# A two-stage RWKV and expert layer: attention result kept in SBUF, MLP split 24/8 in unequal groups

### Which function is being tuned?

```python
xn = layernorm(x)
# attention branch
k, v = mix(xn, time_mix_k) @ Wk.T, mix(xn, time_mix_v) @ Wv.T     # mix with the token before
rwkv = sigmoid(mix(xn, time_mix_r) @ Wr.T) * wkv(k, v)            # wkv: a scan over tokens
s = rwkv @ Wo.T
# feed-forward branch
q = xn @ Wq.T                                                     # product keys: 4 heads, top 8 of 16384
scores, idx = top_pairs(q, keys)                                  # 32 experts per token
w = silu(dot(xn, down_embed[idx])) * softmax(scores)
experts = sum(w * up_embed[idx])
mlp = (silu(xn @ Wg.T) * (xn @ Wu.T)) @ Wd.T                      # inner width 4096
out = x + s * silu(mlp + experts)
```

### What was edited?

The attention result stays in SBUF (`rw_all`, written in place by the sigmoid and the final product of each step), and its store, its reload and the DRAM scratch are gone. The MLP is split 24 blocks in stage 1 and 8 in stage 2, and stage 1's blocks form groups of 8, 4, 3, 3, 3 and 3. Their hidden values and down weights share regions of the arena with other things over time; group 0 keeps its hidden values where the sums `ya` will lie. A group's down products are placed between the next group's first block's units, four token tiles ahead of each; units are dealt to the 32 steps by their cost in multiplies. VectorE adds the second half of the sums itself, where TensorE did it by an identity product. Weight loads rotate over five buffers, later four, instead of six, each issued by itself.

```diff
-GP = 5
-NGRP = 4
+GROUPS = (8, 4, 3, 3, 3, 3)
-NGU = 6
+NGU = 5
...
     for grp in range(NGRP):
-        order += [("mlp", GP * grp + c, b) for c in range(GP) for b in range(NB)]
-        order += [("down", grp, t) for t in range(NT)]
+        for c in range(GROUPS[grp]):
+            for b in range(NB):
+                if grp and c == 0:
+                    order += [("down", grp - 1, t) for t in range(4 * b, 4 * b + 4)]
+                order.append(("mlp", FIRST[grp] + c, b))
+    order += [("down", NGRP - 1, t) for t in range(NT)]
...
+    cost = [0]
+    for what, i, j in order:
+        cost.append(cost[-1] + (16 if what == "mlp" else 2 * GROUPS[i] + (i > 0)))
+
+    step_at = [0]
+    for u0, u1, n1 in ((0, 16, at["down", 1, NT - 1] + 1), (16, 24, at["down", 3, NT - 1] + 1), (24, 32, NUN)):
+        n0 = step_at[-1]
+        for u in range(u0, u1):
+            goal = cost[n0] + (cost[n1] - cost[n0]) * (u + 1 - u0) / (u1 - u0)
+            step_at.append(min(range(n0, n1 + 1), key=lambda n: abs(cost[n] - goal)))
...
     def units(u):
-        return range(9 * u // 2, 9 * (u + 1) // 2)
+        return range(step_at[u], step_at[u + 1])
+
+    def gu_buf(c):
+        return c % NGU if c < 2 * FIRST[2] else (c - 4) % 4
...
         def load_gu(c):
-            e.dma_start(out=gu_w[c % NGU], in_=gu_src(c)).then_inc(ld_gu[c % NGU], 16)
+            e.dma_start(out=gu_w[gu_buf(c)], in_=gu_src(c)).then_inc(ld_gu[gu_buf(c)], 16)
...
-        for ic in range(NGU // 2, NICA):
...
+        for c in range(NGU, 2 * NICA):
+            p = gu_last[c]
+            if c == 9:
+                load_wda(0)
+            grp = grp_of(p // 2)
+            if grp and p == 2 * FIRST[grp]:
+                end = at["down", grp - 1, NT - 1] + 1
+                while n < NTAB + 2 + NCH * cost[end] // cost[NUN]:
+                    cast_tab(n)
+                    n += 1
+                e.wait_ge(pe_u, end)
                 load_wda(grp)
-            end = at["mlp", ic - NGU // 2, NB - 1] + 1
-            while n < NTAB + 2 + 7 * end // 4:
+            end = at["mlp", p // 2, NB - 1] + 1
+            while n < min(NCH, NTAB + 2 + NCH * cost[end] // cost[NUN]):
                 cast_tab(n)
                 n += 1
-            e.wait_ge(pe_u, end)
-            load_gu(2 * ic)
-            load_gu(2 * ic + 1)
+            e.wait_ge(pe_u if p % 2 else pe_g, end)
+            load_gu(c)
...
-        for i in range(NGUX):
+        for i in range(2 * NSEG):
             load_gul(i)
...
             for s, ps, done in ((0, ps_g, pe_g), (1, ps_u, pe_u)):
-                if i:
-                    e.matmul(ps[n % 2], c_identb[:], ya[j][:, ts(s, 512)], start=True, stop=False)
+                if i and s == 0:
+                    e.matmul(ps[n % 2], c_identb[:], ya[j][:, 0:512], start=True, stop=False)
...
-                mm = e.matmul(ps_o[:, ts(n, 512)], rwt[w % 2][:, ts(c)], wo_c[c][:, ts(n, 512)],
+                mm = e.matmul(ps_o[:, ts(n, 512)], rw_t[w][:, ts(c)], wo_c[c][:, ts(n, 512)],
...
-            su = sr[u // 2 % 2][:, :, u % 2, :]
+            su = rw_all[:, 4 * b:4 * b + 4, m, :]
...
             if what == "down":
-                e.tensor_copy(out=ya[j][:, 512:1024], in_=ps_u[n % 2]).then_inc(dv_h1, 1)
+                if i:
+                    e.tensor_tensor(out=ya[j][:, 512:1024], in0=ya[j][:, 512:1024], in1=ps_u[n % 2],
+                                    op=ALU.add).then_inc(dv_h1, 1)
+                else:
+                    e.tensor_copy(out=ya[j][:, 512:1024], in_=ps_u[n % 2]).then_inc(dv_h1, 1)
                 return
```

More of the change, by code:

```diff
@@ L30 @@
 NG = 32
-GP = 5
-NGRP = 4
-NICA = GP * NGRP
+GROUPS = (8, 4, 3, 3, 3, 3)
+NGRP = len(GROUPS)
+FIRST = [sum(GROUPS[:g]) for g in range(NGRP + 1)]
+NICA = FIRST[-1]
 NICB = NIC - NICA
 NSEG = NICB // 4
-NGU = 6
+NGU = 5
 A_YA = 0
-A_HA = A_YA + NT * 2048
-A_WDA = A_HA + NB * 4 * GP * 256
-A_WK = A_WDA + GP * 2048
+A_RW = A_YA + NT * 2048
+A_WK = A_RW + NT * 2048
 A_WV = A_WK + 16384
@@ L47 @@
 A_XN = A_WQ + 8192
-A_GU = A_XN + KC * XS * 2
-A_ZB = A_GU + NGU * 2048
+A_ZB = A_XN + KC * XS * 2
 A_Z2 = A_ZB + 2 * 2 * 516 * 4
-A_SR = A_Z2 + 2 * 2048
-A_Q = A_SR + 2 * 2048
+A_Q = A_Z2 + 2 * 2048
 A_TK = A_Q + 4096
 A_KEYS = A_TK + 4096
[L55 to L60, removed]
-B_PD = A_WK + 9 * 4096
[L62 to L66, removed]
+A_GU = A_KEYS + 2048
+A_X = A_GU + 4 * 2048
+A_END = A_X + 5 * 2048
+H_AT = [None, [A_RW + 24576, A_RW + 28672, A_RW + 16384, A_RW + 20480]]
+H_AT += [[A_RW + 24576, A_RW + 28672, A_X]] * 2 + [[A_X, A_WQ, A_WQ + 4096]] * 2
+W_AT = [[A_X + (1 + c) * 2048 for c in range(4)] + [A_RW + 16384 + c * 2048 for c in range(4)],
+        [A_X + (1 + c) * 2048 for c in range(4)]] + [[A_X + (2 + c) * 2048 for c in range(3)]] * 4
+B_SLOT = [A_WK + i * 4096 for i in range(9)] + [A_MIX + 12288 + i * 4096 for i in range(3)] + [A_ZB]
+B_PD = A_WK + 9 * 4096
+B_XNL = B_PD + 4096
+B_XF = B_XNL + 2048
 B_HM = B_XF + 2048
 B_HT = B_HM + NSEG * 1024
-B_DG = B_HT + NSEG * 1024
-B_XT = A_WQ
+B_XT = [A_MIX, A_MIX + 4096, A_WQ, A_WQ + 4096]
+B_OT = A_MIX + 8192
 B_GU = A_XN
[L72 to L75, removed]
+B_WO = [A_ZB + 4096 + c * 2048 for c in range(4)] + [A_Q + c * 2048 for c in range(4)]
+B_DG = A_Q + 8192
+B_WD = A_GU
+assert B_HT + NSEG * 1024 <= A_MIX and B_GU + 2 * NSEG * 8192 <= A_ZB
+assert B_WO[3] + 2048 <= A_Q and B_DG + 1024 <= A_GU and B_WD + NICB * 2048 <= A_END
 def ts(i, n=128):
@@ L101, in build @@
     d_tabb = nc.dram_tensor("tabb", [NEXP, 2048], BF16, kind="Internal").ap()
-    d_rw = nc.dram_tensor("rw_scr", [NT, 128, KC * 128], BF16, kind="Internal").ap()
     guards = []
@@ L132, in build @@
     wfin = alloc("wfin", [128, 32], F32)
-    arena = alloc("arena", [128, (A_END + 4096) // 4], F32)
+    arena = alloc("arena", [128, A_END // 4], F32)
     ar_b = arena.ap().bitcast(BF16)
@@ L156, in build @@
     den = [zbuf[i][:, 0, 0:512] for i in range(2)]
-    sr = [b16(A_SR + i * 2048, 1024).rearrange("p (t a n) -> p t a n", t=4, a=2) for i in range(2)]
+    rw_all = b16(A_RW, NT * 1024).rearrange("p (t m n) -> p t m n", t=NT, m=KC)
+    rw_t = [b16(A_RW + t * 2048, 1024) for t in range(NT)]
     gu_w = [b16(A_GU + i * 2048, 1024) for i in range(NGU)]
-    h_a = [b16(A_HA + b * GP * 1024, 4 * GP * 128).rearrange("p (t c n) -> p t c n", t=4, c=GP)
-           for b in range(NB)]
-    wda = [b16(A_WDA + i * 2048, 1024) for i in range(GP)]
+    h_ya = b16(A_YA, NT * 1024).rearrange("p (t c n) -> p t c n", t=NT, c=8)
+    wda = [[b16(o, 1024) for o in W_AT[g]] for g in range(NGRP)]
     ya = [b16(A_YA + t * 2048, 1024) for t in range(NT)]
@@ L179, in build @@
     wd_ic = [b16(B_WD + i * 2048, 1024) for i in range(NICB)]
-    wo_c = [b16(B_WO + i * 2048, 1024) for i in range(KC)]
+    wo_c = [b16(o, 1024) for o in B_WO]
     xnl = b16(B_XNL, 1024)
-    rwt = [b16(B_RWT + i * 2048, 1024) for i in range(2)]
     xf = b16(B_XF, 1024)
@@ L185, in build @@
     ht = [b16(B_HT + i * 1024, 512) for i in range(NSEG)]
-    xt = [f32(B_XT + i * 4096, 1024) for i in range(2)] + [f32(B_XT2 + i * 4096, 1024) for i in range(2)]
+    xt = [f32(o, 1024) for o in B_XT]
     ot = f32(B_OT, 1024)
@@ L189, in build @@
     diag = [b16(B_DG + i * 256, 128) for i in range(4)]
-    gu_late = [b16(B_GU + i * 8192 if i < NGUX else B_GUL, 4096).rearrange("p (j k n) -> p j k n", j=4, k=KC)
+    gu_late = [b16(B_GU + i * 8192, 4096).rearrange("p (j k n) -> p j k n", j=4, k=KC)
                for i in range(2 * NSEG)]
@@ L222, in build @@
     ld_gu = [sem("ld_gu%d" % i) for i in range(NGU)]
-    ld_wda = [sem("ld_wda%d" % i) for i in range(GP)]
-    st_rw = [sem("st_rw%d" % i) for i in range(2)]
+    ld_wda = [sem("ld_wda%d" % i) for i in range(8)]
     gath = [sem("gath%d" % i) for i in range(NSLOT)]
@@ L228, in build @@
     ld_wo = sem("ld_wo")
-    ld_rw = [sem("ld_rw%d" % i) for i in range(2)]
     ld_xt = [sem("ld_xt%d" % i) for i in range(4)]
@@ L259, in build, with grp_of, h_block @@
     for grp in range(NGRP):
-        order += [("mlp", GP * grp + c, b) for c in range(GP) for b in range(NB)]
-        order += [("down", grp, t) for t in range(NT)]
+        for c in range(GROUPS[grp]):
[4 more added lines that the diff above has]
+    order += [("down", NGRP - 1, t) for t in range(NT)]
     at = {x: n for n, x in enumerate(order)}
     NUN = len(order)
-    def h1_part(ic, b):
-        return h_a[b][:, :, ic % GP, :]
-    def units(u):
-        return range(9 * u // 2, 9 * (u + 1) // 2)
+    def grp_of(ic):
+        return max(g for g in range(NGRP) if FIRST[g] <= ic)
+    cost = [0]
[7 more added lines that the diff above has]
+            step_at.append(min(range(n0, n1 + 1), key=lambda n: abs(cost[n] - goal)))
+    assert step_at[-1] == NUN and all(b - a >= 4 for a, b in zip(step_at, step_at[1:]))
+    def units(u):
+        return range(step_at[u], step_at[u + 1])
+    def gu_buf(c):
+        return c % NGU if c < 2 * FIRST[2] else (c - 4) % 4
```

(110 more changed lines are left out.)

### What did one profiled run look like?

One profiled execution on the slowest core, in us unless ns is written; L12 is line 12 of the kernel. 1 busy time (PEld: TensorE's weight loads), 2 busy tenths in 40 slices (PEclk: granted clock), 3 DMA queues, 4 the chain that ended last, 5 costly groups with the idle time before them and its releaser, 6 DMA issues.

```text
span 1792.0 us, 24697 instructions; the slowest of 8 cores (1772.3 to 1792.0 us)
## 1 busy us (share of the span) xinstructions
PE 1346.3 (75%) x5952; PEld 562.6 (31%) x5952; DVE 1255.1 (70%) x2891; ACT 853.4 (48%) x1717; POOL 825.1 (46%) x908
## 2 busy tenths in 40 slices
PE   1699879987999699980546777777777677776767
PEld 1344334432444244330212222222223232322322
DVE  6756785678667866770437777777777777877767
ACT  3634553455444644430325555455555554555545
POOL 3212122222222222224556667667776666676764
PEclk9999989998999999995768989988898898999889
DMA  9999999999999999999999999999999999999996
GB/s 231 178 118 123 124 108 124 124 121 112 124 123 123 114 132 119 115 111 184 260 261 320 325 329 317 325 323 319 321 325 319 319 330 324 316 323 324 319 319 227
DMA packets 147851, 405.62 MB, mean 226 GB/s; under 512 B 15872, under 2 KB 24064, under 8 KB 147712
## 3 DMA queue, kind: packets, MB, share of 16 engines
q0 software_dynamic: 129760, 370.47, 93.6%
q1 hardware_dynamic: 9360, 29.36, 4.9%
q10 hardware_dynamic: 8592, 4.22, 1.2%
HBM read 493.38 MB, written 79.69 MB: 320 GB/s over the span
## 4 chain that ended last, share of the span: by engine, by line
DMA 57%; issue 16%; PE 10%; DVE 6%; POOL 5%; ACT 4%; another core or an unknown queue 1%; DVEq 0%; ACTq 0%; POOLq 0%
DMA tabb<-upE 22%; DMA arena<-tabb,expi 18%; DMA tabb<-downE 17%; ACT arena L1167 3%; PE ps_b L574 3%; DVE arena L976 3%; POOL arena L421 2%; PE ps_a L640 2%; PE ps_b L585 2%; PE ps_d L640 2%; DVE arena L983 1%; DVE arena L927 1%; ACT wfin L1172 1%; POOL arena L388 1%
## 5 line engine op out<-in xcount | busy, mean ns | idle before, releaser
L421 POOL DMA_INDIRECT arena<-tabb,expi x512 | 617.9, 1207 | 304.4 <-issue 143.8
L976 DVE SCALAR_TENSOR_TENSOR arena<-arena 128x1024 bf16<-128x1024 bf16 x256 | 313.0, 1223 | 135.4 <-DMA arena<-tabb,expi 108.2
L1167 ACT ACTIVATE arena<-arena 128x1024 bf16<-128x1024 bf16 x256 | 270.4, 1056 | 234.8 <-DVE arena L983 182.4
L640 PE MATMUL ps_a<-arena 128*128 128x512 bf16 x512 | 169.6, 419 | 194.4 <-DVE arena L927 173.4
L640 PE MATMUL ps_d<-arena 128*128 128x512 bf16 x512 | 169.1, 420 | 116.5 <-DVE arena L927 89.5
L927 DVE TENSOR_SCALAR arena<-c_identb,wfin,probs 128x128 bf16<-128x128 bf16 x512 | 168.6, 329 | 76.1 <-ACT wfin L1172 55.7
L983 DVE TENSOR_TENSOR arena<-arena 128x1024 bf16<-128x1024 bf16 x256 | 175.9, 687 | 47.1 <-DMA arena<-tabb,expi 41.5
L343 POOL DMA_DIRECT2D tabb<-upE x128 | 66.3, 518 | 304.3 <-DMA tabb<-upE 292.6
L343 POOL DMA_DIRECT2D tabb<-downE x128 | 66.3, 518 | 265.4 <-DMA tabb<-downE 252.5
L1172 ACT ACTIVATE wfin<-dots 128x1 f32<-128x1 f32 x512 | 100.8, 202 | 160.9 <-DVE arena L976 91.1
L445 PE MATMUL ps_b<-arena 128*128 128x512 bf16 x640 | 151.8, 379 | 10.6 <-DVE arena L870 9.9
(11 more groups left out here) (130 smaller groups left out, 2054.0 us busy)
## 6 DMA issues: line engine op xcount, KB each, us to landing
tabb<-downE POOLq DMA_DIRECT2D x128, 256.0 KB, 16.3
tabb<-upE POOLq DMA_DIRECT2D x128, 256.0 KB, 16.3
arena<-x_nat SPq DMA_DIRECT2D x32, 512.0 KB, 12.4
arena<-wgS POOLq DMA_DIRECT2D x32, 256.0 KB, 16.3
arena<-wuS POOLq DMA_DIRECT2D x32, 256.0 KB, 17.4
arena<-wdT POOLq DMA_DIRECT2D x32, 256.0 KB, 18.5
arena<-tabb,expi POOLq DMA_INDIRECT x512
out_nat<-arena SPq DMA_DIRECT2D x15, 512.0 KB
```

What stands on the lines that cost most here:

```text
L421: e.indirect_dma_start(out=gslot[n % NSLOT], out_offset=None, in_=d_tabb, in_offset=IndirectOffsetOnAxis(ap=expi[:, n:n + 1], axis=0)).the ...
L640: mm = e.matmul(ps_e[w % 2][:, ts(n, 512)], diag[g % 4], gslot[slot][:, 1024 + n * 512:1536 + n * 512], start=(g == 0), stop=(g == NG - 1))
L976: e.scalar_tensor_tensor(out=gslot[slot][:, 0:1024], in0=gslot[slot][:, 0:1024], scalar=1.0, in1=xnl, op0=ALU.mult, op1=ALU.mult, accum_ou ...
L1167: e.activation(out=pdot[q % 2], in_=pdot[q % 2], func=AF.Copy, accum_out=dots[:, g:g + 1]).then_inc(ac_dots, 1)
```

### What were the times without the change?

| quantity | value |
|---|---|
| timed runs | median 1864.8 us (1819.31 to 1890.89, 3 runs) |
| profiled execution | 1793.8 us, span 1792.0 us |
| busy share: PE, DVE, ACT, POOL | 75%, 70%, 48%, 46% |
| DMA: software queue's share of 16 engines | 93.6% |
| mean granted TensorE clock, cores | 0.904 to 0.923 |
| chain that ended last: DMA, issue, PE | 57%, 16%, 10% |

### Faster or slower?

Change in run time: +3.7%.

The changed kernel took 1869.7 us (median of 6 runs, 1866.88 to 1899.22); the kernel before 1814.03 us (6 runs, 1796.64 to 1890.89; three of them are those of the table of before). The ratio is 1.0367, 95% interval 1.0319 to 1.0415: slower. The profiled execution took 1868.54 us, with a span of 1867.0 us. Disturbed runs are left out of every ratio here, so a ratio need not be that of two medians.

What follows compares the result with a forecast made beforehand. Both stages were taken as DMA-full, with TensorE nearly as tight in stage 1. Stage 2 losing 30 us, and stage 1 ending near 835 us but overlapped, gave 30 to 35 us off 1,794; likeliest 1,812 us, range 1,750 to 1,855.

Steps and rivals of the forecast that it cites:

- faster by over 2%: Whole kernel: the outcome class given the highest chance, 0.52, against 0.33 within 2% and 0.15 slower by over 2%.
- the prediction's sum: Whole kernel: stage 1's added multiplies, stalls won back, overlap and stage 2's savings together take 30 to 35 us off 1,794.
- The base of the forecast: Time before the change: profiled execution 71 us under the timed median, with 2% taken off both for the likeliest time.
- Stage 2 shortens by about 30 us: Stage 2, by DMA alone: 13 us of attention-result reloads and 17 us of weight loads leave it, 30 us in all.
- The store dropped from stage 1 saves DMA time: Stage 1: keeping the attention result in SBUF drops 4.22 MB of stores, 21 us of DMA time.
- stage 1 stays level by DMA alone: Stage 1: 21 us of dropped stores against 17 us of entering weight loads leave its DMA time level.
- The added multiplies cost TensorE 78 us: TensorE in stage 1: 384 multiplies more, 16 identity sums fewer, 368 at 0.213 us each, 78 us.
- Spreading the sums among MLP units wins 50 us of stalls back: TensorE in stage 1: stalled down stretches lose some 70 us; spread among MLP units, 50 us of it comes back.
- The late loads and the start of stage 2 overlap the last sums: End of stage 1: TensorE's 51 us idle for late loads and gathers is overlapped; first stage-2 multiply stays near 855 us.
- The strongest way to slower: weight buffers behind casts starve TensorE: Stage 1: four buffers behind queued casts cost 5 us in 16 blocks, the extra 78 us is not recovered: 1,900 us.

### Why was the prediction wrong?

It forecast 1,812 us and faster by over 2% as the likeliest; the kernel took 1869.7 us, 3.7% more than before. The main cause of that: stage 1 of the kernel before had no room on TensorE for the work that moved in, and the new arrangement added waits instead of removing them. The first gather, with which stage 2 starts, came 100 us later (933.3 us instead of 832.9), and stage 2 gave back 25. In the prediction's sum TensorE's stage 1 grew by 28 us, 78 for the multiplies that moved in less 50 for stalls won back; it grew by 137, 91 us of them busy and 45 idle. The base of the forecast was off too: it started from a timed median of 1864.8 us, which over six runs was 1814.0.

- **Stage 2 shortens by about 30 us.** Right: 25 us (933.7 us from the first gather to the end instead of 959.1). DMA was full there before and after (share 0.99 and 1.00, 322 and 318 GB/s), so what counted was the bytes that left. After the first gather these were the reload of the attention result and eight weight loads, 6.3 MB or some 20 us at 318 GB/s; the other four of the twelve loads left the stretch ahead of it. What the remaining 5 us are was not isolated.
- **The store dropped from stage 1 saves DMA time.** The 4.2 MB are gone, but DMA did not set stage 1's end: its share there fell from 1.02 to 0.91 while the stage grew by 137 us. That stage 1 stays level by DMA alone was beside the point.
- **The added multiplies cost TensorE 78 us.** Right but for the clock: TensorE was busy 91 us longer, with 373 more multiplies in the trace and 0.221 us for each where it had been 0.218 (mean granted clock 0.94 instead of 0.97). With 68 us of repeated multiplies put into the kernel before and nothing else changed, its last stage-1 product came 62 us later, the first gather 44 us later, and the kernel took 2.2% longer (ratio 1.0218; medians 1830.3 and 1795.0 us). At that rate, as an estimate, the change's 368 multiplies account for some 71 us of the 137 by which stage 1's last product moved (807 to 944 us).
- **Spreading the sums among MLP units wins 50 us of stalls back.** This is the step that failed. TensorE's idle time in stage 1 rose from 76 to 121 us, 45 us the wrong way. Nor was there so much to win: the prediction had read some 70 us of loss from the stretches with down products, but TensorE's waits at the down units (one is the down products of a group of blocks for one token tile, added to the partial sum) came to 41 us in the kernel before, besides what the lower clock after them cost. The stalls had been read as a matter of where the down products stand. The runs showed another cause: the program lets TensorE run ahead by two units' results, and VectorE evicts them in order behind its attention step, some 10 us (594.5 to 604.3 us in one step). What TensorE can do meanwhile is two units long. An MLP unit (gate and up products of one block) is 16 multiplies, 3.4 us; a down unit had 10 or 12, and now has 16 in the first group, 9 in the second and only 7, or 1.5 us, in the four groups of 3, and there are 96 of them instead of 64. TensorE's waits at them rose by 36 us to 77, those for weights by 14; the other waits fell by 4 together. When the first down units of a step were evicted in the middle of VectorE's step, with no work changed, the waits ahead of the sums fell from 71.9 to 45.9 us, the last product came 21 us earlier and the ratio went from 1.037 to 1.029 (the intervals overlap; the trace of every core shows the last product 21 to 30 us earlier). When the sums were put in a row again, the last product came 10 to 17 us earlier on every core (ratio 1.033, its interval overlapping too): of the same 71.9 us of waits 53 were left, and 14 of the 19 us gone stood ahead of MLP units instead. So spreading the sums won nothing, and by the trace it lost a little.
- **The late loads and the start of stage 2 overlap the last sums.** Right: the first gather came 11 us ahead of the last product, where it had come 26 us behind it. It saved 37 us of a stage that had grown by 137; the first multiply of stage 2, forecast to stay near 855 us, came at 960.6.
- **The strongest way to slower: weight buffers behind casts starve TensorE.** The outcome was foreseen, the mechanism was not the main one: of the 80 us that it set for this (5 us in 16 blocks), TensorE waited 14.4 us for weights in all of stage 1, where it had waited 0.5. The queue did stand still for 134 us at the groups and DMA ran dry, which looks like a cause. With ten more casts queued ahead of each such wait the casts ended 23 us sooner, and TensorE's last product came no sooner (949 us against 944); the first gather came 9 us sooner, where it then waited for TensorE. The idle DMA followed TensorE.

The Trainium skill, Perfetto Trace Analysis, section Identifying Performance Opportunities (Optimization Strategy), says that the same gap repeating on an engine that should be saturated can mean too little SBUF or PSUM for the next tile. The trace agrees: the repeated wait stands at the first multiply of a down unit, 71.9 us in all, where the unit two before still held its place in PSUM. No run here gave the units more PSUM.

Open: of the 66 us by which stage 1's last product moved beyond the added multiplies, moving the evictions took back 21. The rest was not isolated; the remaining waits ahead of the sums (45.9 us), those for weights (14.4 us) and the lower clock after waits (mean granted 0.94 in stage 1, 0.97 before) lie in it together.

### What carries over to other kernels?

When work moves from a stage that one engine limits to another stage, price it where it lands: an engine that idles a tenth of a stage in short waits for ordered work of others need not have room there. Here nearly all of what was added came out at the stage's end (62 of 68 us). Before splitting a product into shorter units, set two units' length, or as many as PSUM holds, against the longest stretch in which the evicting engine does something else; if it is less, evict within that stretch. A queue or a DMA engine that stands idle after a change is first to be asked whom it waits for.

### What did the runs show that was not expected?

Multiplies cost more to add to one kernel than they gave back when left out of the other. 68 us added to the kernel before delayed its last stage-1 product by 62 us; 82 us left out of the changed kernel brought it only 31 us earlier, with idle time up from 121 to 157 us and the mean granted clock down from 0.94 to 0.91, the new idle time standing ahead of MLP units, for VectorE (17 us more) and for weights (some 10 us more). The two kernels differ in more than these multiplies, so the comparison shows the size and not a law. And a wait costs twice: after 6.75 us of it, three multiplies took 1.48 us instead of 0.81, TensorE being back at 1.2 GHz (granted clock 0.50).
